# A decoder layer: normalisations without a mean, scores' biases in a freed row, other load and engine orders

### What does this kernel compute?

```python
x = _layernorm(x + attn(x))      # linear attention: 16 heads of 8, causal, chunks of 128, then @ Wo + bo
x = _layernorm(x + xattn(x))     # 16 heads of 64 over 32 context rows, softmax of scores / 8 with a causal mask
x = _layernorm(x + ffn(x))       # 8 experts, two per token: silu(x @ gate) * (x @ up) @ down, weighted
# x is (4, 512, 128), the context (4, 32, 128)
# linear attention: Q, K = feature(x @ Wq), feature(x @ Wk), feature(z) = z + 1 if z > 0 else exp(z)
#   out[t] = Q[t] . sum_{s<=t} K[s]^T V[s] / (Q[t] . sum_{s<=t} K[s] + 1e-6)
# cross attention: scores = (x @ Wq + bq) . (c @ Wk + bk), values c @ Wv + bv, then @ Wo + bo
# layernorm: (x - mean) / sqrt(var + 1e-5) over 128 features
```

### Which lines change?

The weights and bias of the first output projection, and the rows of `VW`, are centred over the features; a column of 1/128 beside the projections' weights gives the mean of x, which the first residual subtracts. So `y1` and `y2` have mean zero, and the variance is a mean of squares, taken on ScalarE. As `x1` sums to zero, the last feature's weights are subtracted from the others of `wq`, and the freed row 127 of `x1T` holds ones and carries the scores' biases; `crow`, its three loads and its preparation go. The loads are put in another order and partly on another queue, and the steps and the order of all operations in the pipeline's loops change on every engine.

```diff
@@ loads
             sp.dma_start(xT_sb[:, 0:P], xT[:, 0:P]).then_inc(xt_loaded[B], 16)
+            sp.dma_start(wk_sb, wk).then_inc(S["ld_wk"], 16)
             sp.dma_start(c32[:, 0:C_REV], consts[:, 0:C_REV]).then_inc(S["ld_const"], 16)
-            sp.dma_start(wk_sb, wk).then_inc(S["ld_wk"], 16)
+            sp.dma_start(wq_sb, wqT).then_inc(S["ld_wq"], 16)
             sp.dma_start(xT_sb[:, P:T], xT[:, P:T]).then_inc(xt_loaded[0], 16)
             sp.dma_start(wv_sb, wv).then_inc(S["ld_wv"], 16)
+            sp.dma_start(wo2_sb, wo2).then_inc(S["ld_wo2"], 16)
+            sp.dma_start(wo1_sb, wo1).then_inc(S["ld_wo1"], 16)
...
-            for k in range(3):
-                sp.dma_start(crow[k:k + 1], c_partsT[:, k, :]).then_inc(S["crow_ld"], 16)
@@ TensorE
-            for s in range(NT + 10):
+            for s in range(NT + 20):
...
-                    mm(ps[5][:], x1T[:, t % 2, :], G[:, b, :], start=True, stop=False)
-                    last = mm(ps[5][:].rearrange("p (h m) -> p h m", m=M), onesb, crow[:, :, b * M:(b + 1) * M],
-                              start=False, stop=not first)
+                    last = mm(ps[5][:], x1T[:, t % 2, :], G[:, b, :], start=True, stop=not first)
...
-                    mm(ps[0][:, 0:3 * D], xT_sb[:, t * P:(t + 1) * P], wqkv_sb[:], start=True, stop=True).then_inc(S["qkv_ps"], 1)
+                    mm(ps[0][:, 0:3 * D + 1], xT_sb[:, t * P:(t + 1) * P], wqkv_sb[:], start=True, stop=True).then_inc(S["qkv_ps"], 1)
...
-                        last = nc.tensor.transpose(ps[5 + b % 2][:, t * D:(t + 1) * D], vwT[:, b, t * P:(t + 1) * P], ident)
+                        last = mm(ps[5 + b % 2][:, t * D:(t + 1) * D], vwT[:, b, t * P:(t + 1) * P], centre, start=True, stop=True)
@@ ScalarE
-            for s in range(NT + 8):
+            for s in range(NT + 15):
...
+                    act_f(squares[:, 0, t % 2, :], y1[:, t % 2, :], ACT.Square, scale=float(D) ** -0.5,
+                          accum_out=var1[:, t:t + 1]).then_inc(S["var1_ready"], 1)
...
-                    act_f(x1[:, t % TPB, :], y1[:, t % 2, :], ACT.Identity, bias=nb1[:, t % 4, 0:1],
-                          scale=rs1[:, t % 4, 0:1]).then_inc(S["x1_ready"], 1)
+                    act_f(x1[:, t % TPB, :], y1[:, t % 2, :], ACT.Identity, scale=rs1[:, t:t + 1]).then_inc(S["x1_ready"], 1)
@@ GpSimd
-            for s in range(NT + 6):
+            for s in range(NT + 9):
+                g.tensor_tensor(wq_sb[:, :, 0:D - 1], wq_sb[:, :, 0:D - 1],
+                                wq_sb[:, :, D - 1:D].broadcast_to([P, NPAIR, D - 1]), ALU.subtract).then_inc(S["wq_sub"], 1)
...
-                    g.tensor_tensor(negm1[:, t % 4, :], mv1[:, t % 4, 0:1], neg1, ALU.mult)
...
-                    g.tensor_tensor(nb1[:, t % 4, :], rs1[:, t % 4, :], negm1[:, t % 4, :], ALU.mult).then_inc(S["nb1_ready"], 1)
@@ VectorE
-            for s in range(NT + 11):
+            for s in range(NT + 8):
...
-                    TT(y1[:, t % 2, :], ps[7][:, P:P + D], xb_all[:, t, :], ALU.add).then_inc(S["y1_ready"], 1)
+                    STT(y1[:, t % 2, :], ps[7][:, P:P + D], vn[:, t % NVN, D:D + 1], xb_all[:, t, :], ALU.subtract, ALU.add
+                        ).then_inc(S["y1_ready"], 1)
...
-                    v.bn_stats(st[:, 0, t % 2, :], y1[:, t % 2, :]).then_inc(S["st1_ready"], 1)
...
-                    v.bn_aggr(mv1[:, t % 4, :], st[:, 0, t % 2, :]).then_inc(S["var1_ready"], 1)
```

More of the change, by code:

```diff
@@ L52 @@
 C_BLK = C_TRI + P
-C_CUM = C_BLK + P
-C_REV = C_CUM + P
+C_CEN = C_BLK + P
+C_CUM = C_CEN + P
+C_HALF = C_CUM + P
+C_EPS = C_HALF + 16
+C_NEG = C_EPS + 1
+C_EPSZ = C_NEG + 1
+C_REV = C_EPSZ + 1
 C_IOTA = C_REV + P
@@ L59 @@
 C_DUMMY = C_TOK + NPK
[L60 to L64, removed]
+NCONST = C_DUMMY + NSLOT
+NVN = 6
 Z_BANK = (None, None, 5, 5, 6, 6, 7, 2)
@@ L95, in decoder_layer @@
         S = {n: ctx.enter_context(nc.semaphore(n)) for n in SEMS}
+        xb_made = [ctx.enter_context(nc.semaphore(f"xb_made{c}")) for c in range(B)]
         x_loaded = [ctx.enter_context(nc.semaphore(f"x_loaded{c}")) for c in range(B)]
@@ L104, in decoder_layer @@
         cb = sb("cb", [P, NCONSTB], BF16)
-        wqkv_sb = sb("wqkv_sb", [P, 3 * D])
-        wo1_sb = sb("wo1_sb", [P, D])
-        bo1_sb = sb("bo1_sb", [P, D])
+        wqkv_sb = sb("wqkv_sb", [P, 3 * D + 1])
+        wob_sb = sb("wob_sb", [P, 2, D])
+        wob_sum = sb("wob_sum", [P, 2])
+        wo1_sb, bo1_sb = wob_sb[:, 0, :], wob_sb[:, 1, :]
         router_sb = sb("router_sb", [P, E])
@@ L156, in decoder_layer @@
         y2 = sb("y2", [P, 2, D])
[L157 to L167, removed]
+        squares = sb("squares", [P, 2, 2, D])
+        var1 = sb("var1", [P, NT])
+        var2 = sb("var2", [P, NT])
+        ve1 = sb("ve1", [P, NT])
+        ve2 = sb("ve2", [P, NT])
+        rs1 = sb("rs1", [P, NT])
+        rs2 = sb("rs2", [P, NT])
         x1 = sb("x1", [P, TPB, D])
@@ L317, in head_product @@
                           t[r, h % NPAIR, :], start=True, stop=True)
[L319 to L336, removed]
             def context_scores(k):
                 pe.wait_ge(S["kt_sb"], 1)
-                if k == 0:
-                    pe.wait_ge(S["ld_wq"], 16)
+                pe.wait_ge(S["wq_ready"], 1)
                 wait(pe, S["g_sb"], k)
@@ L372, in _ @@
                     context_keys()
-                if s == 5:
-                    context_values(1)
-                t = s - 7
+                t = s - 16
                 if live(t):
                     if t == 0:
[L378 to L404, removed]
@@ L416, in _ @@
                     last.then_inc(S["sc_ps"], 1)
[L417 to L431, removed]
@@ L432, in _ @@
-                t = s - 10
-                if live(t):
-                    pe.wait_ge(S["x2_ready"], t + 1)
-                    pe.wait_ge(S["y1_ready"], min(t + 5, NT))
-                    nc.tensor.transpose(ps[7][:, 2 * P:3 * P], x2_all[:, t, :], ident).then_inc(S["x2t_ps"], 1)
[L437 to L440, removed]
-                t = s - 8
-                if live(t):
-                    if t == 0:
-                        pe.wait_ge(S["vw_sb"], 2)
-                    pe.wait_ge(S["pn_ready"], t + 1)
-                    wait(pe, S["y2_ready"], t)
-                    for k in range(KT4):
-                        last = nc.tensor.transpose(ps[6][:, k * P:(k + 1) * P], pn[:, t % 2, k * P:(k + 1) * P], ident)
-                    last.then_inc(S["pt_ps"], 1)
@@ L461, in _ @@
-                t = s - 4
-                if live(t):
-                    if t == 0:
-                        pe.wait_ge(S["vt_sb"], 1)
-                    wait(pe, S["out_ready"], t)
-                    mm(ps[3][:, 0:P], qkT[:, t % 2, P:2 * P], cumul, start=True, stop=True).then_inc(S["kc_ps"], 1)
-                t = s - 5
-                if live(t):
-                    if t == 0:
-                        pe.wait_ge(S["csT_sb"], 1)
-                    pe.wait_ge(S["out_ready"], t + 1)
-                    wait(pe, S["logits_ready"], t - 4)
-                    nc.tensor.transpose(ps[7][:, 0:P], on_t[:, t % 2, :], ident).then_inc(S["outT_ps"], 1)
@@ L474, in _ @@
-                if s == 4:
-                    context_bias_rows()
-                t = s - 4
-                if live(t) and t % TPB < TPB - 1:
-                    mm(ps[4][:, 0:D], qk[:, t % 3, D:2 * D], vn[:, t % 2, :], start=t % TPB == 0, stop=True,
-                       skip_group_check=True).then_inc(S["s_ps"], 1)
-                t = s - 2
+                t = s - 12
                 if live(t):
@@ L489, in _ @@
                     wait(pe, S["qt_sb"], t)
-                    mm(ps[0][:, 0:3 * D], xT_sb[:, t * P:(t + 1) * P], wqkv_sb[:], start=True, stop=True).then_inc(S["qkv_ps"], 1)
+                    mm(ps[0][:, 0:3 * D + 1], xT_sb[:, t * P:(t + 1) * P], wqkv_sb[:], start=True, stop=True).then_inc(S["qkv_ps"], 1)
+                t = s - 20
+                if live(t):
+                    pe.wait_ge(S["y1_ready"], min(t + 6, NT))
+                    wait(pe, S["logits_ready"], t)
+                    nc.tensor.transpose(ps[7][:, 2 * P:3 * P], x2_all[:, t, :], ident).then_inc(S["x2t_ps"], 1)
@@ new lines, in _ @@
+                if s == 0:
+                    context_scores(0)
+                if s == 3:
+                    context_value_heads()
+                if s == 13:
+                    context_values(1)
+                if s == 12:
+                    context_values(0)
+                t = s - 14
+                if carried(t):
+                    pe.wait_ge(S["qu_ready"], t + 1)
+                    mm(ps[3][:, 2 * P:2 * P + D], qkT[:, t % 2, 0:P], sblk[:, t % 2, :], start=True, stop=True).then_inc(S["inter_ps"], 1)
@@ new lines, in _ @@
+                t = s - 18
+                if live(t):
+                    pe.wait_ge(S["pt_sb"], t + 1)
+                    for k in range(KT4):
```

(224 more changed lines are left out.)

228 lines of the change are left out of this document (59 added, 169 removed).

### Where does the old version spend its time?

The page is one execution under the profiler, slowest core; times in us unless marked ns, Lnnn a source line. Parts: engine busy times, 40 slices in busy tenths (PEclk is TensorE's granted clock), DMA queues, the critical chain, the costliest instruction groups (busy, mean ns, idle before and its releaser), DMA issues.

```text
span 293.7 us, 5313 instructions
## 1 busy us (share of the span) xinstructions
PE 239.5 (82%) x1518; PEld 185.3 (63%) x1523; DVE 180.0 (61%) x478; ACT 139.5 (47%) x359; POOL 174.8 (60%) x264
## 2 busy tenths in 40 slices
PE   0799999999999999886402499999999999895760
PEld 0785655666666666664301399888888888784360
DVE  0147999999999999987489573333333333331461
ACT  1023555555555666445325356656565555550041
POOL 2026486687677777665304747777777777773070
PEclk9998999999999999999755589999999999998695
DMA  6960680000000000000000101121111111221923
GB/s 215 334 182 2 263 384 2 0 10 20 9 10 9 11 9 12 9 19 9 27 0 2 36 18 48 55 54 54 45 54 54 45 54 54 51 47 37 264 77 90
DMA packets 16241, 19.61 MB, mean 67 GB/s; under 512 B 2432, under 2 KB 13568, under 8 KB 15968
## 3 DMA queue, kind: packets, MB, share of 16 engines
q1 hardware_dynamic: 12864, 12.73, 13.2%
q0 software_dynamic: 2496, 5.12, 6.7%
q10 hardware_dynamic: 864, 1.56, 1.6%
HBM read 14.73 MB, written 4.65 MB: 66 GB/s over the span
## 4 chain that ended last, share of the span: by engine, by line
PE 39%; POOL 22%; DVE 16%; issue 9%; DMA 8%; ACT 2%; SPq 1%; ACTq 0%; POOLq 0%; DVEq 0%; another core or an unknown queue 0%
POOL expert_rows L781 10%; POOL xg L786 10%; PE bank L458 4%; PE bank L390 4%; PE bank L421 4%; DMA early<-in_wv 3%; PE bank L411 3%; PE bank L490 3%; DVE qu L873 2%; DMA xg<-x_rows,src_row 2%; PE bank L448 2%; PE bank L316 2%; PE bank L520 2%; DMA early<-expert_rows 2%; PE bank L530 2%
## 5 line engine op out<-in xcount | busy, mean ns | idle before, releaser
L1048 DVE TENSOR_TENSOR qu<-kv,bank 128x384 f32<-128x384 f32 x39 | 21.6, 554 | 55.9 <-PE bank L530 55.3
L781 POOL DMA_INDIRECT expert_rows<-yx,dst_row x39 | 39.5, 1014 | 15.9 <-issue 10.7
L786 POOL DMA_INDIRECT xg<-x_rows,src_row x39 | 38.6, 991 | 16.8 <-issue 11.0
L760 POOL TENSOR_TENSOR kv<-qk,vn 128x1024 f32<-128x1024 f32 x16 | 31.6, 1972 | 21.7 <-DVE qk L950 21.7
L688 ACT ACTIVATE early<-wgu_sb 128x768 f32 x39 | 32.9, 843 | 20.4 <-issue 14.2
L538 PE MATMUL bank<-wdn_sb,qu 128*128 x234 | 35.5, 288 | 1.5 <-DVE yx L1043 0.6
L520 PE MATMUL bank<-xgT,early 128*128 128x128 f32 x234 | 34.9, 287 | 0.7 <-ACT xgT L696 0.5
L530 PE MATMUL bank<-xgT,early 128*128 128x128 f32 x234 | 33.4, 280 | 0.0
L538 PEld LDWEIGHTS bank<-wdn_sb,qu 128*128 128x128 f32 x234 | 29.1, 191 | 6.2 <-issue 5.6
L520 PEld LDWEIGHTS bank<-xgT,early 128*128 128x128 f32 x234 | 30.5, 199 | 2.7 <-issue 2.7
L692 ACT ACTIVATE kv<-bank 128x384 f32<-128x384 f32 x39 | 19.2, 491 | 25.6 <-PE bank L520 25.6
(11 more groups left out here) (173 smaller groups left out, 505.7 us busy)
## 6 DMA issues: line engine op xcount, KB each, us to landing
wgu_sb<-in_wgu SPq DMA_DIRECT2D x1, 3072.0 KB, 10.3
early<-expert_rows SPq DMA_DIRECT2D x8, 256.0 KB, 4.8
wdn_sb<-in_wdn SPq DMA_DIRECT2D x1, 1536.0 KB, 13.3
x_all<-in_xn SPq DMA_DIRECT2D x4, 256.0 KB, 7.8
x_rows<-x_all SPq DMA_DIRECT2D x16, 64.0 KB, 1.5
out_rows<-early SPq DMA_DIRECT2D x4, 256.0 KB, 2.3
xT_sb<-in_xT SPq DMA_DIRECT2D x3, 256.0 KB, 7.8
xg<-x_rows,src_row POOLq DMA_INDIRECT x39, 2.5
```

The costliest lines, as they stand in the source:

```text
L760: g.tensor_tensor(kv[:, t % 2, :].rearrange("p (e h d) -> p e h d", e=DH, d=DH), qk[:, t % 3, D:2 * D].rearrange("p (h d) -> p h d", d=DH) ...
L781: g.indirect_dma_start(y_dram, bass.IndirectOffsetOnAxis(ap=dst_row[:, t:t + 1], axis=0), yx[:, t % UNR, :], None).then_inc(y_scattered[t ...
L786: g.indirect_dma_start(xg[:, j % UNR, :], None, x2_dram, bass.IndirectOffsetOnAxis(ap=src_row[:, j:j + 1], axis=0)).then_inc(xg_loaded[j % ...
L1048: TT(aT[:, sl, :], sg[:, sl, :], ps[1][:, 0:FP], ALU.mult).then_inc(S["a_ready"], 1)
```

### What were the times without the change?

| | |
|---|---|
| time, median of 3 | 293.15 us (291.96 to 295.18) |
| the profiled execution: its time, its span | 295.52 us, 293.7 us |
| PE, DVE, ACT, POOL busy over the span | 239.5, 180.0, 139.5, 174.8 us |
| PE, DVE, ACT, POOL busy from 75 to 90 us | 15.00, 14.53, 9.52, 11.00 of 15.00 us |
| PE, DVE, ACT, POOL busy from 120 to 135 us | 12.18, 12.97, 8.27, 8.44 of 15.00 us |
| the chain's last attention product, then the first routing operation | 142.91 us, 143.61 us |

### What happened to the run time?

New time over old: 0.9575, so faster.

The changed kernel takes 280.91 us (279.54 to 281.80, four executions) against 292.93 us: the ratio is 0.9575, with an interval of 0.9507 to 0.9643. It is faster by 12 us, nearly twice the forecast 6.65 us. The traced executions have spans of 279.3 and 293.7 us; that difference, 14.4 us, is larger because the traced execution of before took 295.52 us, 2.6 us above its median.

What follows compares the result with a forecast made beforehand. Before the routing, about half the span, TensorE was taken as the bound with VectorE only a little behind. Savings of 2.1 (TensorE), 1.6 (fill), 1.5 (start) and 1.5 us (drain), together some 6.5, gave 286.5 us, range 280 to 293.

Steps and rivals of the forecast that it cites:

- the drain: End of the stretch before routing, chain going from engine to engine: shorter normalisations and one step less bring 1.5 us.
- four tiles of the fill: Pipeline fill before routing: about four tiles bound by VectorE save 0.4 us each by losing bn_stats and bn_aggr, 1.6 us.
- ten tiles bound by TensorE save 0.21 us each: Steady stretch before routing: removing the product of the bias rows on TensorE saves 2.1 us in all.
- busy without a gap: Steady stretch: TensorE runs a tile in 6.72 us without a gap, the chain of waits staying on it 55 to 124 us.
- The start: Kernel start, 9.91 us wait for a weight load: loads by first use and scores' products put first bring 1.5 us.
- The way to the other side: Pipeline loops: new orders make in-order engines wait, 0.5 us a tile over sixteen tiles beyond savings, 298 us; slower chance 0.12.
- ScalarE at no cost: Stretch before routing: ScalarE, half idle, receives two squares a tile, counted as nothing.

### Why was the forecast right in direction and half in size?

- **The main cause.** Two causes of about equal size: less work on two full engines, TensorE and VectorE, and new orders that closed waits between the engines. The new arithmetic in the old orders took 287.89 us, 5.6 us off by its ratio of 0.9810 to the kernel before; the old amount of work on these two engines in the new orders 287.97 us, 4.9 us off by 0.9833; both together are the change, 12 us off by 0.9575. The new loads stand in both runs, so what they bring is counted in both. The remaining 1.5 to 2 us lie inside the intervals of the two runs, so the times don't show that the two causes help each other. For the drain one trace of each points to it (below).
- **Work.** Of the two pieces taken away, moving the statistics of the normalisations from VectorE to ScalarE is worth most: putting them back on VectorE alone cost 6.5 us, and VectorE was then busy 15.00 of 15 us. The forecast counted them in four tiles of the fill only, 1.6 us. It treated VectorE as the second engine in the steady stretch and didn't count it in the drain, where TensorE runs out of work before VectorE does: with the statistics on VectorE the stretch from the last projection to the last router product took 34.6 us, without them 30.0. About 1.4 of these 4.6 us, an estimate, came through TensorE's clock: after 2.05 us without work it was granted 0.59 from 120 to 124 us, where the change had 1.00.
- **The step that failed: "ten tiles bound by TensorE save 0.21 us each".** The 0.21 us was right for the removed product: with the product alone put back the kernel took 284.18 us and its period rose from 6.10 to 6.31 us. But a tile became 0.53 us shorter by TensorE's starts over four tiles. The other 0.32 us were delays of about 0.1 us inside a row of matmuls that looked unbroken in the trace of before: weight loads that waited for VectorE (at the product with `sblk`, the sums carried over from earlier tiles) and for ScalarE (at the router's product, right behind the transposition of the probabilities `pn`), so that the next starts came late. They stayed at the old size when only the work was new (router 0.24 us from its start to the next), and closed with the new orders (0.14 us). The forecast read "busy without a gap" as "full", and its chain of waits as staying on TensorE from 55 to 124 us; that chain left it four times for VectorE's product `qu`, at 69.98, 96.66, 116.50 and 123.22 us.
- **The drain**, forecast at 1.5 us, gave 6.1 us by the traces. The forecast saw the chain go from engine to engine and took that for latency of the operations. It was a loop, closed by ScalarE's order: copy of one tile's transposed probabilities, then the next tile's exponential, sum, reciprocal, product on GpSimd, transposition, 4.07 us a turn. With the old orders it was still there, 4.06 us. In the changed kernel the exponential stands first and the router's products of the last tiles start 3.0 to 3.5 us apart. But the orders alone don't bring it: from the last projection to the last router product it was 36.1 us before, 34.8 with the new work alone, 34.7 with the new orders alone and 30.0 with both. With the new work alone the chain of waits went round the loop for the last tiles; with the new orders alone VectorE was busy 15.00 of 15 us from 105 to 120 us. This fits that each limit hid what the other change was worth, by one trace of each.
- **The start**, forecast at 1.5 us, gave 1.6 us to the first projection (17.95 to 16.37 us). That the two agree is partly luck: the changed kernel has four groups of sixteen context products ahead of it where three stood before. With the new loads and the old orders, and the same three groups, the first projection started at 13.83 us.
- **The way to the other side**, new orders that make in-order engines wait, did not occur in the change, but it is real and was priced too low at 0.5 us a tile: with the one exponential moved back behind the copy the changed kernel took 308.46 us, about 1.56 us a tile more in the steady stretch (7.66 against 6.10).
- **ScalarE at no cost** was right for the place that the change chose and not in general: in the old orders, squares at the end of ScalarE's step left 292.79 us, and one step later behind the denominators' copy 287.89 us.

What stays open: what the loads are worth in the whole time was not tried apart from the rest, GpSimd's smaller work was not put back, and which of the many moved operations in the new orders matter beyond the exponential was not tried either.

### What carries over to other kernels?

In a pipeline over several in-order engines, compare period with period, and inside it each product's time from its start to the next start with the shortest that the same shape shows anywhere: a row that has no idle time may still hold waits at some of its weight loads. For each engine that is nearly full ask what happens where its neighbour runs out of work, since what is taken from it there comes on top: here 4.6 us in the drain, beside 0.31 us a tile in the steady stretch. And follow the chain round once in the steady stretch and in the drain: where it comes back to the same operation one tile later it is a loop. Here less work on the full engines left it as it was (4.07 and 4.06 us a turn), and one moved operation made another. And where two limits lie close together, as in this drain, either remedy alone shows little.

### What did the hardware show that was not expected?

The order of two operations on an engine that is busy for 10.5 of 15 us was worth 27.6 us of a 281 us kernel. And the granted clock early in the kernel differs between executions of like programs: 0.61, so mostly the lower of its two levels (1.2 and 2.4 GHz), from 20 to 24 us in the traced execution of before, after a start with 7.92 us of idle time and a further wait of 0.94 us on TensorE, and 1.00 in all of the first 105 us in that of the change, which had waited 5.42 and 1.46 us. But the run with the one exponential moved, whose start has the same loads and much the same waits (5.26 and 1.65 us), had 0.57 from 12 to 16 us. What decides it was not tried.
